# Reordering the first stage of a three-stage block kernel and moving one subtraction to GpSimd

## What was changed

TensorE: six input projections instead of five stand ahead of the late queries and keys; between the state groups stand single transposes (`turn2`) and halves of `values`, and the last value groups come behind all state groups. ScalarE: a one-column exponential stands ahead of `state_copy`; the reads of the first two input projections stand in the turn before, ahead of the last logarithm; some `v_read` and `qk_hi` stand later. GpSimd: all four `qk_lo` of each sequence, taken from VectorE.

```diff
--- before.py
+++ after.py
@@ -297,6 +297,7 @@
             d_sb = fsb("d_sb", [P, NC])
             b_qk = fsb("b_qk", [P, 4])
             b_v = fsb("b_v", [P, KC])
+            spare = fsb("spare", [P, 1])
 
             x_ahead = fsb("x_ahead", [P, NT, D])
             x_res = fsb("x_res", [P, NT, D])
@@ -543,8 +544,8 @@
                                     src[:, 2 * u + a, k * P:(k + 1) * P], ident[:])
                         return last
 
-                    def tile_pair(u, lhs, weight, chunks, bias=None):
-                        for a in range(2):
+                    def tile_pair(u, lhs, weight, chunks, tiles=(0, 1), bias=None):
+                        for a in tiles:
                             t = 2 * u + a
                             cols = ps[:, Y_BANK[u % 2], a * D:(a + 1) * D]
                             for k in range(chunks):
@@ -593,7 +594,7 @@
                             pe.wait_ge(sem["residual1"], at("residual1", s, u - 1))
                         else:
                             pe.wait_ge(sem["residual0"], at("residual0", s, u + 3))
-                        tile_pair(u, xt, w_ffn_t, KC, b_ffn_h).then_inc(sem["branch1"], 1)
+                        tile_pair(u, xt, w_ffn_t, KC, bias=b_ffn_h).then_inc(sem["branch1"], 1)
 
                     def state_in(s):
                         pe.wait_ge(sem["u_ready"], at("u_ready", s, NC))
@@ -653,17 +654,20 @@
                             pe.wait_ge(sem["feature_major1"], at("feature_major1", s - 2, u + 3))
                         turn(u, x_ahead).then_inc(sem["turned0"], 1)
 
-                    def values(s, u):
-                        pe.wait_ge(sem["feature_major2"], at("feature_major2", s, u + 1))
-                        if u >= 2:
-                            pe.wait_ge(sem["v_ready"], at("v_ready", s, u - 1))
-                        else:
-                            pe.wait_ge(sem["residual1"], at("residual1", s, u + 3))
-                        tile_pair(u, xt, w_attn_sb[:, :, 2 * D:3 * D], KC).then_inc(sem["v_proj"], 1)
+                    def values(s, u, tiles=(0, 1)):
+                        if 0 in tiles:
+                            pe.wait_ge(sem["feature_major2"], at("feature_major2", s, u + 1))
+                            if u >= 2:
+                                pe.wait_ge(sem["v_ready"], at("v_ready", s, u - 1))
+                            else:
+                                pe.wait_ge(sem["residual1"], at("residual1", s, u + 3))
+                        last = tile_pair(u, xt, w_attn_sb[:, :, 2 * D:3 * D], KC, tiles)
+                        if 1 in tiles:
+                            last.then_inc(sem["v_proj"], 1)
 
                     def body(s, late=True, back=True, front=True, ahead=True):
                         if front:
-                            for u in range(5):
+                            for u in range(6):
                                 in_proj(s, u)
                         for u in range(NU):
                             if late and u < len(QK_LATE):
@@ -671,7 +675,7 @@
                             if back:
                                 out_proj(s - 1, u)
                         if front:
-                            for u in range(5, 12):
+                            for u in range(6, 12):
                                 in_proj(s, u)
                         if back:
                             turn1(s - 1, 0)
@@ -707,17 +711,26 @@
                         if back:
                             turn2(s - 1, 0, ahead)
                             turn2(s - 1, 1, ahead)
-                        for u in range(NU - 1):
-                            if front:
-                                state_out(s, 2 * u + 2)
-                                state_out(s, 2 * u + 3)
-                            if back:
-                                values(s - 1, u)
-                                if u + 2 < NU:
-                                    turn2(s - 1, u + 2, ahead)
-                        if back:
+                        if front:
+                            state_out(s, 2)
+                            state_out(s, 3)
+                        if back:
+                            turn2(s - 1, 2, ahead)
+                            values(s - 1, 0, (0,))
+                        if front:
+                            state_out(s, 4)
+                            state_out(s, 5)
+                        if back:
+                            values(s - 1, 0, (1,))
+                            turn2(s - 1, 3, ahead)
+                        if front:
+                            state_out(s, 6)
+                            state_out(s, 7)
+                        if back:
+                            values(s - 1, 1)
+                            values(s - 1, 2)
                             qk(s - 1, 0, front)
-                            values(s - 1, NU - 1)
+                            values(s - 1, 3)
                             for u in range(1, 5):
                                 qk(s - 1, u, front)
 
@@ -813,20 +826,19 @@
                                              ACT.Identity).then_inc(sem["v_ready"], 1)
 
                     def body(s, late=True, back=True, front=True, ahead=True):
-                        if front:
-                            in_proj_read(s, range(4))
+                        if front and not back:
+                            in_proj_read(s, range(2))
+                        if front:
+                            in_proj_read(s, range(2, 6))
                         if late:
                             qk_mid(s - 2, 1)
-                        if front:
-                            in_proj_read(s, (4,))
-                        if late:
                             qk_hi(s - 2, 5)
                             qk_hi(s - 2, 6)
                             qk_mid(s - 2, 2)
                             qk_hi(s - 2, 7)
                             qk_mid(s - 2, 3)
                         if front:
-                            in_proj_read(s, (5, 6, 7))
+                            in_proj_read(s, (6, 7))
                         if back:
                             apply(1, s - 1, (4, 5))
                         if front:
@@ -856,6 +868,8 @@
                         if ahead:
                             feature_major(0, s + 1, (0, 1))
                         if front:
+
+                            nc.scalar.activation(spare[:], one[:], ACT.Exp)
                             state_copy(s)
                         if ahead:
                             feature_major(0, s + 1, (2, 3))
@@ -868,26 +882,26 @@
                             exp_dt(s, 2)
                             exp_dt(s, 3)
                         if back:
-                            v_read(s - 1, 0)
                             feature_major(2, s - 1, (2,))
                         if front:
                             exp_dt(s, 4)
                             exp_dt(s, 5)
                         if back:
+                            v_read(s - 1, 0)
                             feature_major(2, s - 1, (3,))
-                            v_read(s - 1, 1)
                         if front:
                             exp_dt(s, 6)
                             exp_dt(s, 7)
                             log_dt(s, 0)
                             decay(s, 0)
                         if back:
+                            v_read(s - 1, 1)
                             v_read(s - 1, 2)
-                            qk_hi(s - 1, 0)
                         if front:
                             log_dt(s, 1)
                             decay(s, 1)
                         if back:
+                            qk_hi(s - 1, 0)
                             v_read(s - 1, 3)
                             qk_hi(s - 1, 1)
                             qk_hi(s - 1, 2)
@@ -897,6 +911,8 @@
                         if back:
                             qk_mid(s - 1, 0)
                             qk_hi(s - 1, 3)
+                        if ahead:
+                            in_proj_read(s + 1, range(2))
                         if front:
                             log_dt(s, 3)
                             decay(s, 3)
@@ -916,6 +932,17 @@
                     qk_hi(n_seq - 1, 7)
                     qk_mid(n_seq - 1, 3)
 
+                @block.gpsimd
+                def _(pool):
+                    def qk_lo(s, n):
+                        pool.wait_ge(sem["qk_mid"], at("qk_mid", s, n + 1))
+                        nc.gpsimd.tensor_tensor(part[:, 2, n, :], rest[:, n % 2, :], part[:, 1, n, :],
+                                                ALU.subtract).then_inc(sem["qk_lo"], 1)
+
+                    for s in range(n_seq):
+                        for n in range(4):
+                            qk_lo(s, n)
+
                 @block.vector
                 def _(dve):
                     def stats_of(r, s, some):
@@ -1018,11 +1045,6 @@
```

(13 more changed lines are left out.)

## The computation

```python
x = x + mamba(layernorm(x))            # in-projection, conv of 4 taps, silu, state scan, gate, out-projection
x = x + ffn(layernorm(x))              # x rounded to a 6-bit grid in blocks of 32, one 256x256 product
x = x + attention(layernorm(x))        # 16 heads of 16, causal
x = x + ffn(layernorm(x))

# in mamba
dt = clip(softplus(dt_raw @ W_dt + b_dt), 0.0001, 1.0)
Bp = B_raw @ W_Bp
ub = u * Bp
h = h * (1.0 - dt) + ub                # scan over the tokens
y = (h + D_param * u) * silu(z)
```

## The kernel as it stood

| what | value |
|---|---|
| time, median of 3 | 3715.02 us (3710.28 to 3716.31) |
| profiled execution: its own time | 3712.89 us |
| profiled execution: span | 3710.7 us |
| granted clock of TensorE, mean | 0.984 |
| busy, share of span: PE, DVE, ACT, POOL | 94%, 86%, 64%, 14% |
| busy of 1200 us in the first stage (100 to 1300 us): PE, DVE, ACT, POOL | 1150.2, 1104.6, 779.3, 0.0 us |
| start of the last two `out_proj` groups, in two turns of the loop one after the other | 820.77, 909.69 us |

### One profiled run, no edit

The page is one execution under the profiler, slowest core; times in us unless marked ns, Lnnn a source line. Parts: engine busy times, 40 slices in busy tenths (PEclk is TensorE's granted clock), DMA queues, the critical chain, the costliest instruction groups (busy, mean ns, idle before and its releaser), DMA issues.

```text
span 3710.7 us, 61783 instructions
## 1 busy us (share of the span) xinstructions
PE 3473.4 (94%) x21447; PEld 1904.5 (51%) x21704; DVE 3202.4 (86%) x5936; ACT 2378.8 (64%) x4226; POOL 517.1 (14%) x652
## 2 busy tenths in 40 slices
PE   6999999999999996799999999999999999999997
PEld 3555555555555554344455455455445545545544
DVE  6899999999999987688988988988988898898895
ACT  5566666666666663276666766766666666676674
POOL 0000000000000000112222212221221222221123
PEclk8999999999999998799999999999999999999999
DMA  2122222222222212644444434443344344443311
GB/s 82 40 81 92 88 88 80 88 80 80 83 80 80 80 69 80 122 70 77 75 75 76 71 68 71 76 85 55 70 87 75 59 76 75 76 76 73 61 30 46
DMA packets 160087, 278.15 MB, mean 75 GB/s; under 512 B 26928, under 2 KB 77360, under 8 KB 151664
## 3 DMA queue, kind: packets, MB, share of 16 engines
q1 hardware_dynamic: 159856, 275.08, 32.6%
HBM read 172.24 MB, written 101.71 MB: 74 GB/s over the span
## 4 chain that ended last, share of the span: by engine, by line
PE 42%; DVE 12%; ACT 3%; issue 2%; POOL 0%; DMA 0%; SPq 0%; another core or an unknown queue 0%; DVEq 0%; POOLq 0%; ACTq 0%
PE ps L1252 12%; PE ps L1213 11%; PE ps L1235 9%; DVE m_part L1557 8%; PE ps L1278 3%; PE ps L1295 3%; PE ps L1217 2%; ACT prob L1436 2%; ACT xn_c L1454 1%; PE ps L1261 1%; PE ps L1286 1%; DVE xn_c L283 1%; DVE xq_c L278 0%; DVE qs_c L269 0%; PE ps L1269 0%
## 5 line engine op out<-in xcount | busy, mean ns | idle before, releaser
L1436 ACT ACTIVATE prob<-ps 128x512 f32<-128x512 f32 (+1 forms) x2432 | 1270.7, 581 | 668.3 <-PE ps L1235 503.1
L1557 DVE TENSOR_REDUCE m_part<-ps 128x1 f32<-128x512 f32 (+3 forms) x2432 | 1445.1, 653 | 236.6 <-PE ps L1217 129.5
L1213 PE MATMUL ps<-k_stack,q_stack 96*128 96x512 bf16 (+3 forms) x3072 | 852.2, 332 | 66.6 <-DVE m_part L1557 34.6
L1235 PE MATMUL ps<-q_stack,k_stack 128*128 128x512 bf16 x2815 | 729.8, 321 | 7.4 <-ACT prob L1436 1.1
L1252 PE MATMUL ps<-prob,v_sb 128*17 128x512 f32 (+3 forms) x6144 | 570.3, 489 | 22.8 <-issue 4.3
L1520 POOL TENSOR_SCALAR_AFFINE_SELECT prob<-prob 128x512 f32<-128x512 f32 x512 | 333.3, 663 | 1624.2 <-ACT prob L1436 1624.2
L533 PE MATMUL ps<-xt,w_in_sb 128*128 128x512 f32 x1024 | 465.3, 602 | 29.7 <-ACT xc_pad L766 24.7
L1213 PEld LDWEIGHTS ps<-k_stack,q_stack 96*128 96x128 bf16 x3072 | 288.8, 98 | 385.0 <-DVE m_part L1557 233.2
L1235 PEld LDWEIGHTS ps<-q_stack,k_stack 128*128 128x128 bf16 x3072 | 268.4, 97 | 251.4 <-ACT prob L1436 77.7
L1217 PE MATMUL ps<-mask_qk,ident_h 128*128 128x128 bf16 x2048 | 396.5, 222 | 0.0
L533 PEld LDWEIGHTS ps<-xt,w_in_sb 128*128 128x128 f32 x1024 | 190.5, 192 | 263.4 <-issue 208.0
(11 more groups left out here) (139 smaller groups left out, 4261.0 us busy)
## 6 DMA issues: line engine op xcount, KB each, us to landing
parts_dram<-part SPq DMA_DIRECT2D x192, 256.0 KB, 2.1
q_stack<-parts_dram SPq DMA_DIRECT2D x384, 128.0 KB, 4.5
k_stack<-parts_dram SPq DMA_DIRECT2D x384, 128.0 KB, 6.9
v_dram<-v_aug SPq DMA_DIRECT2D x16, 1088.0 KB, 4.2
v_sb<-v_dram SPq DMA_DIRECT2D x16, 1088.0 KB, 6.1
x_ahead<-in_L_attn_a_x SPq DMA_DIRECT2D x16, 1024.0 KB, 6.3
x_res<-in_L_attn_a_x SPq DMA_DIRECT2D x16, 1024.0 KB, 7.5
mid_dram<-x_mid SPq DMA_DIRECT2D x16, 1024.0 KB, 5.0
```

The costliest lines, as they stand in the source:

```text
L1213: last = nc.tensor.matmul(out_cols, q_stack[0:STACK, h, qt * P:(qt + 1) * P], k_stack[0:STACK, h, seg * BANK:seg * BANK + w], start=True, ...
L1235: last = nc.tensor.matmul(ps[:, E_BANK[x % 3], m * w:(m + 1) * w], k_stack[:, h, kb * P:(kb + 1) * P], q_stack[:, h, q0:q0 + w], start=Tru ...
L1436: nc.scalar.activation(prob[:, y % PROBS, j * PACK[i]:(j + 1) * PACK[i], 0:w], ps[:, E_BANK[x % 3], 0:PACK[i] * w].rearrange("p (h q) -> p ...
L1557: nc.vector.tensor_reduce(m_part[:, seg, j:j + heads, qt], src, axis=AX.X, op=ALU.max, negate=True).then_inc(sem["max_read"], 1)
```

## Timing with the edit

The kernel now needs 0.62% more time.

The changed kernel takes 3737.95 us (median of 4, 3735.20 to 3742.62) where the kernel before, on the same chip, takes 3715.66 us: ratio 1.0062, 95% interval 1.0050 to 1.0075. The forecast was 3665 us, range 3650 to 3692.

A forecast was written before the change was run, and what follows sets the result against it. The prediction took TensorE and VectorE to bound each other in the first stage, then TensorE alone once its waits went: 3.2 us over 15.5 sequences, 50 us, so 3715 - 50 = 3665 us, range 3650 to 3692.

The forecast's parts named there:

- TensorE then sets the pace alone: First stage: VectorE needs 77 us a sequence, below TensorE's 85.1, so at most 3.8 us less for each of about 16.
- The way to the other side: First stage: VectorE stands still through GpSimd's subtractions, 10.5 us a sequence, giving 90.8 us and about 3745 us; slower 0.05.
- The wait of 1.45 us for the read of a bank: TensorE's input projections, first stage: moving the reads of the first two banks ahead removes 1.45 us a sequence.
- The scans started earlier: VectorE, first stage: closer state groups feed it earlier, so its scans and gates should end some 2.6 us sooner.
- The early exponential: State projections: a dummy exponential puts the 1.28 us table load into ScalarE's idle time, so TensorE's 0.68 us wait goes.
- the 50 that were forecast: First stage: 3.2 us less over 15.5 sequences, 50 us; fill, drain and second stage gain nothing.

## Looking back

### Why the forecast of 3665 us was wrong

The kernel became 0.62% slower, not 1.4% faster. Two delays together made the loss. The main cause is one GpSimd subtraction per turn of the loop (the first `qk_lo`) that falls on the chain of scans and gates on VectorE (a gate is VectorE's product of a scan's result with `z_sb`). It makes the second of four gates take 3.15 us instead of 1.22. With nothing changed but that this subtraction waits for the gates, the kernel takes 3693.8 us instead of 3738.0; and the kernel before with nothing but the four subtractions moved to GpSimd takes 3768.6 us instead of 3717.2. The second is a wait of 1.57 us on the same chain, which comes from the reordering on ScalarE; with either delay alone the changed kernel is still faster than the one before (3700.6 and 3693.8 us against about 3717).

**The step that failed: VectorE loses four subtractions and needs only 77 us a sequence against TensorE's 85.1, so "TensorE then sets the pace alone".** It treated VectorE's time as a sum over the turn. What limits the turn is a chain: TensorE's state projections, VectorE's products, four scans and gates, and TensorE's output projection. None of the removed subtractions stood between the state projections and the last gate (the first came behind it), so that part of the chain got nothing, and it got a collision of 1.93 us and a wait of 1.57 us, which the forecast had at nothing. The relief was real, but small: with the subtractions back on VectorE two waits of TensorE grew from 0.31 and 0.57 to 1.10 and 0.82 us.

**The way to the other side was named, with 3745 us, but the sum in it was another, and that its number came near is luck.** That VectorE stands still while GpSimd works was right. But it had VectorE stand still through all four subtractions, an estimated 10.5 us, and compared that with the turn as a whole; neither the wait of 1.57 us nor the lower clock was in it. Each took 2.1 us when undisturbed, and together they lengthened VectorE's work by only 3.7 us (1.93 in the gate, 1.73 in a convolution); the other two stretched nothing. Of the 3.7 us the 1.93 on the chain cost time; with the subtraction held back VectorE still lost 2.8 us behind the gates, and TensorE's waits were as short as with all four subtractions on VectorE (0.94 and 0.95 us ahead of the output projection). A chance of 5% was far too low for something that the profile already allowed one to place: before the change the part that the subtraction waits for was done at 887.69 us and the second gate started at 887.82. The Trainium skill, "SBUF — State Buffer", section "Who interferes with whom", states that a VectorE instruction with two SBUF inputs contends with a GpSimd instruction that reads SBUF, that the port they share is an exclusive lock, and that the order of issue decides which of the two blocks. The traces agree in both directions: the gate, 0.06 us later than GpSimd, took 3.15 us and ended 1.1 us after GpSimd's end, and in the kernel with `qk_hi` put back, where the gate came first, GpSimd was the longer one (2.77 us instead of 2.12) and then the next scan (4.22 us instead of 2.28). The same section exempts VectorE instructions with at most one SBUF input outside its two-port modes, and here too the trace agrees: the sum with a PSUM bank took its usual 0.69 us during a subtraction (922.19 us, GpSimd 920.76 to 922.89).

**A wait that was not seen.** The diff moves the first `qk_hi` behind the second logarithm on ScalarE. VectorE needs it right behind the first scan and stood 1.57 us for it. With that one line put back the kernel takes 3700.6 us, 37 us less than the changed kernel, so this second cause is nearly as large as the first with its 44 us. Both put right give 58 us and not 81: the lower clock goes with either one, and once the collision is gone TensorE's wait is only 0.94 us, less than the 1.57 that are left to take off.

**The clock.** The forecast had TensorE's clock at its upper level throughout. With 1.93 and 1.57 us added to the chain, and 1.9 us taken off it ahead of the first scan, TensorE's waits gathered in one place: one of 2.87 us, beside small ones of 0.57, 0.31 and 0.21, where before two of 1.45 and 1.66 us stood apart, with one of 0.68. Behind it 8 of 14 output projections ran partly at 1.2 GHz (granted clock 0.68 over 5.4 us, 0.50 within it) and took 1.7 us longer, 8 x 1.7 = 13.6 us in all; the other 0.8 us a turn over 13 turns make 10.4 us, together 24.0 where the first stage became 23.3 us longer. In the loop's turns waits of 0.8 to 1.7 us never brought the clock down; one of 3.60 us, in the kernel before with only the subtractions moved, did so in every turn. The Trainium skill, "TensorE: Matmul & The Clock Gate", section "What's actually happening", states that the gate falls to 1.2 GHz when the engine has been idle and rises to 2.4 GHz once it is busy; by the two levels (granted clock 0.50 and 1.00) the trace agrees.

**What held.** The wait of 1.45 us for the read of a bank went. The scans started earlier, though by 1.9 us and not 2.6. The early exponential took its table load off ScalarE's path, but TensorE's wait fell only from 0.68 to 0.57 us: VectorE's first product starts 1.9 us behind the first state projection, where it was 2.0. With the two mistakes taken out (the subtraction held back, the `qk_hi` in its old place) the kernel takes 3680.3 us, 1.0% faster than before, at 86.6 us a turn. That is 36 us of the 50 that were forecast, and TensorE's waits of 0.57, 0.30 and 0.20 us, left in each turn, are about what is missing: 86.6 us a turn where the forecast came to 85.7.

What stays open: how much the early exponential and the closer state groups are worth one by one. They were only tried together.

### What to carry to other kernels

Before moving work to GpSimd, ask at which moment it will run and what VectorE does then. In these traces, where GpSimd's subtraction met a gate, a scan or a convolution tap of VectorE's, the later one stood until the other had ended, and that cost time only where it lay on the chain. A semaphore wait that holds GpSimd back to a stretch in which VectorE has slack (here worth 44 us) can be the whole difference between a loss and a gain; and one joined wait of TensorE (here 2.87 us) can cost more than the same idle time in two pieces (1.45 and 1.66 us), since here its clock fell behind the joined one.

### What the runs showed of the hardware

- Contention between GpSimd and VectorE appears in no column of waits: both instructions are only longer (gate 3.15 us for 1.22, scan 4.22 for 2.28, subtraction 2.77 for 2.12). A longest duration far above the median of one group is the sign to look for.
- A subtraction over 1024 columns took GpSimd 2.1 us (two back to back 4.21), less than the 2.6 us that an add over 512 columns in 1.31 us had suggested; VectorE needs 1.2 us.
- TensorE's idle time of 2.87 us brought its clock down in some turns of one run and not in others, with the same wait in each.
